# Both layer norms of the third layer's attention: VectorE makes a shift column, ScalarE scales the rows

## What was changed

In this stage both norms become `RowNorm`, which the first layer's stages use already. VectorE still takes the statistics, but then makes only a shift column, minus mean times factor, one small instruction for a chunk; ScalarE applies factor and shift with four `activation` instructions. ScalarE does so for chunks 0 and 1 of the combination norm before its first other work, for the routing norm at step 5 of its order, and for the later combination chunks at step 6, ahead of the copy of the turned rows.

```diff
-                norm, normed = Norm(core, st, "n"), st.sem("normed")
+                norm, normed = Norm(core, st, "n") if softmax else RowNorm(core, st, "n"), st.sem("normed")
...
-            source = Combine(core, st, self.source) if self.source else None
+            source = Combine(core, st, self.source, by_act=True) if self.source else None
...
+                    def apply(c):
+                        norm.apply(act, route.rows(c), chunk(core.h, c), c).then_inc(normed, 1)
+
...
+                    if source:
+                        source.apply(act, 0)
+                        source.apply(act, 1)
                     for k in range(3):
                         ahead(0, k)
                     for n in range(NU + 3):
                         c, k = n // (2 * G), n % (2 * G)
                         if n < NU:
                             ahead(c + 1, k)
+                        if source and k == 6 and c + 2 < NCH:
+                            source.apply(act, c + 2)
+                        if not softmax and due("scale", c, k) is not None:
+                            apply(due("scale", c, k))
...
                     if route:
+                        if not softmax:
+                            apply(NCH - 1)
                         route.copy_pos(act, NCH - 2, ps_m[:, 1, :])
                         route.copy_x(act, NCH - 1, ps_m[:, 0, :])
...
                     def scale(c):
                         to = route.rows(c)
+                        if not softmax:
+                            norm.shift(dve, c)
+                            sc.tag(dve, c)
+                            return
...
                         last.then_inc(normed, 1)
-                        if not softmax:
-                            sc.tag(dve, c)
...
+    def apply(self, act, c):
+        self.norm.apply(act, chunk(self.core.x, c), chunk(self.core.h, c), c).then_inc(self.ready, 1)
+
     def scale(self, dve, c):
+        if self.by_act:
+            self.norm.shift(dve, c)
+            return
         self.norm.scale(dve, chunk(self.core.x, c), chunk(self.core.h, c), c, c % 2).then_inc(self.ready, 1)
```

More of the change, by code:

```diff
@@ L1795, in _ @@
                         if route and not softmax and b % G == 2 and c >= 1:
-                            norm.rstd(pool, c - 1, (c - 1) % 2)
+                            norm.rstd(pool, c - 1)
                         if source and b % G == 2 and c + 2 < NCH:
@@ L1815, in _ @@
                     elif route:
-                        norm.rstd(pool, NCH - 1, 1)
+                        norm.rstd(pool, NCH - 1)
                 @block.vector
@@ L1909, in statistics @@
                         dve.wait_ge(sem["out"], c + 1 if self.wo else G * (c + 1))
-                        norm.statistics(dve, chunk(stream, c), c, c % 2)
+                        if softmax:
+                            norm.statistics(dve, chunk(stream, c), c, c % 2)
+                        else:
+                            norm.statistics(dve, chunk(stream, c), c)
                     def scale(c):
                         to = route.rows(c)
+                        if not softmax:
+                            norm.shift(dve, c)
+                            sc.tag(dve, c)
+                            return
                         if self.norm_rows:
@@ L2633, with __init__ @@
     AHEAD = 4
-    def __init__(self, core, st, r, add=None):
+    def __init__(self, core, st, r, add=None, by_act=False):
+        self.by_act = by_act
         self.core, self.nc, self.r, self.add = core, core.nc, r, add
@@ L2640, in __init__ @@
         self.added, self.used, self.ready = (st.sem(n) for n in ("added", "used", "ready"))
-        self.norm = Norm(core, st, "c")
+        self.norm = RowNorm(core, st, "c") if by_act else Norm(core, st, "c")
     def fetch(self, sp, c):
@@ L2659, in gpsimd @@
     def gpsimd(self, pool, c):
-        self.norm.rstd(pool, c, c % 2)
+        if self.by_act:
+            self.norm.rstd(pool, c)
+        else:
+            self.norm.rstd(pool, c, c % 2)
     def rows(self, dve, c, ks):
@@ L2679, in statistics @@
         dve.wait_ge(self.used, self.per * (c + 1))
-        self.norm.statistics(dve, chunk(self.core.h, c), c, c % 2)
+        if self.by_act:
+            self.norm.statistics(dve, chunk(self.core.h, c), c)
+        else:
+            self.norm.statistics(dve, chunk(self.core.h, c), c, c % 2)
+    def apply(self, act, c):
+        self.norm.apply(act, chunk(self.core.x, c), chunk(self.core.h, c), c).then_inc(self.ready, 1)
     def scale(self, dve, c):
+        if self.by_act:
+            self.norm.shift(dve, c)
+            return
         self.norm.scale(dve, chunk(self.core.x, c), chunk(self.core.h, c), c, c % 2).then_inc(self.ready, 1)
```

## The program it belongs to

```python
def _layernorm(x, axis=-1, eps=1e-05):
    m = jnp.mean(x, axis=axis, keepdims=True)
    v = jnp.var(x, axis=axis, keepdims=True)
    return (x - m) / jnp.sqrt(v + eps)
...
h = h + _L2_ffn_ref(_layernorm(h), ...)      # top-2 experts, weighted sum
h = h + _L3_attn_ref(_layernorm(h), ...)     # causal linear attention with decay, times silu gate
h = h + _L3_ffn_ref(_layernorm(h), ...)      # router (top 4 of 16), routed and shared experts
```

## The kernel as it stood

| what | before |
|---|---|
| time, median of 3 runs | 3379.4 us (3369.47 to 3380.34) |
| profiled execution: time, span | 3378.78 us, 3376.6 us |
| busy over the span: PE, DVE, ACT, POOL | 74%, 55%, 36%, 45% |
| stretch 2657 to 2855 us, idle of DVE before `l3a_pr` (L1877), put down to PE `l3a_ps_o` (L1552) | 52.7 us, 25 times |
| same stretch, idle of PE before `l3a_ps_m` (L2095), put down to DVE `x` (L638) | 7.5 us, 5 times, 1.9 at most |
| 24 us, from 2733 to 2757: PE, DVE, ACT, POOL busy | 21.21, 19.17, 4.80, 12.54 us |
| granted TensorE clock from 2733 to 2757, and from 2757 to 2781 | 0.84, 0.78 of full |

### One profiled run, no edit

How to read it: one execution, slowest core, us unless ns; L and a number is a source line. 1 busy time by engine, 2 the same in 40 slices (tenths; PEclk the granted TensorE clock), 3 DMA queues, 4 the chain that set the end, 5 groups by cost and what they waited for, 6 DMA issues and landing times. The chain is left out here.

```text
span 3376.6 us, 48465 instructions
## 1 busy us (share of the span) xinstructions
PE 2491.3 (74%) x14025; PEld 1933.5 (57%) x14025; DVE 1846.2 (55%) x5474; ACT 1219.5 (36%) x2765; POOL 1520.3 (45%) x1434
## 2 busy tenths in 40 slices
PE   0089899999969949964669873995245598689993
PEld 0056665756647749961447672674234466469992
DVE  8868889787635631128835614677456466301114
ACT  0134334242456625533236541442011112335551
POOL 4356666675431345542111343343757146505552
PEclk9999999999989969986779886887566777899996
DMA  9699900000000137740000061000144211127775
GB/s 142 129 108 121 94 1 10 0 1 10 1 14 16 33 97 212 213 140 14 13 18 17 22 197 58 13 13 5 50 132 131 66 41 45 52 70 226 222 228 157
DMA packets 301222, 264.53 MB, mean 78 GB/s; under 512 B 49737, under 2 KB 263664, under 8 KB 300785
## 3 DMA queue, kind: packets, MB, share of 16 engines
q1 hardware_dynamic: 273456, 220.30, 30.5%
q0 software_dynamic: 23360, 39.95, 3.7%
q10 hardware_dynamic: 4224, 2.10, 0.2%
HBM read 170.55 MB, written 90.33 MB: 77 GB/s over the span
## 5 line engine op out<-in xcount | busy, mean ns | idle before, releaser
L1292 PE MATMUL l0a_ps_a<-s_zb,l0a_w 128*128 128x512 f32 x512 | 244.3, 603 | 13.6 <-DVE l0a_mid L1161 13.3
L986 POOL TENSOR_TENSOR l0a_spec<-l0a_prods 128x1024 f32<-128x1024 f32 x64 | 166.6, 2604 | 150.0 <-DVE l0a_prods L910 149.9
L2600 POOL DMA_INDIRECT returned<-l3f_ex_yout,l3f_ex_back x158 | 155.2, 982 | 65.7 <-issue 65.3
L1304 PEld LDWEIGHTS l0a_ps_o<-l0a_w,l0a_mid 128*128 128x128 f32 x1024 | 132.1, 191 | 66.0 <-issue 49.5
L2514 ACT ACTIVATE l3f_ex_mid<-l3f_ex_ps_u,l3f_ex_weights 128x256 f32<-128x256 f32 x316 | 124.0, 475 | 108.2 <-PE l3f_ex_ps_u L2471 108.1
L910 DVE TENSOR_TENSOR l0a_prods<-l0a_ps_a,s_kf 128x1024 f32<-128x1024 f32 x128 | 150.6, 1218 | 18.8 <-PE l0a_ps_a L820 9.5
L2531 DVE TENSOR_SCALAR l3f_ex_back<-l3f_ex_xin 128x2 int32<-128x2 f32 x79 | 13.4, 170 | 269.4 <-PE l3f_ex_ps_o L2481 269.4
L2367 POOL DMA_INDIRECT slots_in<-l_staged,l_to x128 | 126.8, 990 | 69.5 <-issue 68.9
L2481 PEld LDWEIGHTS l3f_ex_ps_o<-l3f_ex_weights,l3f_ex_mid 128*128 128x128 f32 x1264 | 153.4, 192 | 4.2
L2481 PE MATMUL l3f_ex_ps_o<-l3f_ex_weights,l3f_ex_mid 128*128 128x128 f32 x1264 | 153.8, 275 | 0.0
L2471 PE MATMUL l3f_ex_ps_u<-l3f_ex_xt,l3f_ex_weights 128*128 128x256 f32 x632 | 151.1, 382 | 0.0
(11 more groups left out here) (670 smaller groups left out, 6938.2 us busy)
## 6 DMA issues: line engine op xcount, KB each, us to landing
l3f_ex_weights<-in_L_ffn_packed_dram SPq DMA_DIRECT2D x79, 514.0 KB
l0f_ex_weights<-in_L_ffn_packed_dram SPq DMA_DIRECT2D x64, 514.0 KB
slots_in<-zero SPq DMA_DIRECT2D x1, 24897.0 KB, 217.4
l1f_ex_weights<-in_L_ffn_packed_dram SPq DMA_DIRECT2D x23, 514.0 KB
l3f_ex_xin<-slots_in SPq DMA_DIRECT2D x79, 129.0 KB
slots_in<-zero SPq DMA_DIRECT2D x1, 8256.0 KB, 84.7
l0f_ex_xin<-slots_in SPq DMA_DIRECT2D x64, 129.0 KB
returned<-zero SPq DMA_DIRECT2D x1, 8192.0 KB, 106.9
```

The source lines that it names most:

```text
L986: nc.gpsimd.tensor_tensor(self.spec[:, k, :, :, :].rearrange("p m g n -> p m (g n)"), pairs[:, :, 0, :], pairs[:, :, 1, :], ALU.add).then_ ...
L1292: last = nc.tensor.matmul(self.ps_u[:, t, part, :], self.w1[:, col:col + P], self.xt[:, i % 2, :], start=True, stop=True)
L1304: last = nc.tensor.matmul(self.ps_o[:, i % 2, P * g:P * g + P], self.mid[:, i % 2, m, P * g:P * g + P], self.w2[:, m, :], start=(m == 0), ...
L2600: nc.gpsimd.indirect_dma_start(core.returned[0:last_row + 1, :], bass.IndirectOffsetOnAxis(back[:, k, t:t + 1], 0), yout[:, k, t, :], None ...
```

## On the chip

The edit hardly moved the run time (-0.17%).

The kernel after takes 3367.47 us (median of 20 runs) against 3374.38 us before (20 runs; lowest single times 3360.24 and 3364.84 us). The ratio is 0.9983, with a 95% interval from 0.9976 to 0.9989: 4 to 8 us faster. One of the 20 runs of the kernel after took 13483.82 us, four times as long as the others; the ratio and its interval leave it out, and without it the median is 3367.18 us. The forecast was 3382 us, slower by 0.1% than the 3379.4 us that were known of the kernel before.

What follows compares the result with a forecast made beforehand. TensorE and VectorE were taken to set the pace in turns, TensorE waiting for the routing norm's rows. On 3379.4 us, +2.2 (head) +1.4 (last two turns) -0.7 (seven turns), about +3, gave 3382 us, range 3369 to 3391.

Steps and rivals of the forecast that it cites:

- no gain on the path: Middle chunk, way to the routing norm's rows: ready at about 2750.3 us, against 2750.4 before.
- seven turns at 0.1 us each: TensorE's turns of the routing norm's rows: seven come 0.1 us sooner, -0.7 us in the sum.
- 2748.18: Middle chunk: time in us until which VectorE's shift for the combination norm waits for GpSimd's factor.
- the 0.4 for two shifts and the passing on: Middle chunk, ahead of ScalarE's routing rows: VectorE's two shifts and the passing on take some 0.4 us, an estimate.
- the starting value: Whole kernel: the 3379.4 us known of the kernel before, on which the forecast was built.
- the other side: Slower case: rows 0.7 us late in seven turns, doubled by TensorE's lower clock, 3392 us; chance of over 0.3% slower 0.15.
- VectorE's relief: Each chunk: 2.1 us of scalings leave VectorE, which then waits longer for TensorE, where it stood 2.08 us already.
- the head: Stage start: ScalarE scales chunk 1 before copying turned chunk 0; copy at 2649.3 instead of 2647.08, 2.2 us later.
- the end: Last two routing norms, no combination norm beside them: 1.63 plus 0.2 stands for 1.1, 0.7 us later each.

## Afterwards

### Why the prediction was wrong

**The main cause.** The change made the routing norm's rows ready 0.2 us sooner, and this shortened the time for which TensorE is granted only half its clock around the turn of those rows (their transposition on TensorE, once in each of the eight chunks). From the first to the sixth turn the granted clock rose from 0.76 to 0.85 and the time fell from 137.28 to 121.52 us, with the same products; each of the five gaps between turns took 23.2 to 26.1 us instead of 26.0 to 30.4. Time multiplied by granted clock, an estimate of the same stretch at full clock throughout, is 104 us before and 103 after: the clock carries the gain. The variants agree: 102 to 104 us for four of them, 110 with the routing norm alone on ScalarE, whose waits were longer in themselves, and 114 with unused products, which make up 11.5 of it. Keeping TensorE busy with ten such products while it waits, in the kernel before, shows it by experiment: 0.96 granted and 3363.4 instead of 3375.71 us, though the wait ahead of the turn became no shorter. That 0.2 us are enough shows in the kernel after with one unused activation put ahead of the rows: they came 0.22 us later, and the kernel took 3375.25 us, against 3375.71 before.

The Trainium skill, "TensorE: Matmul & The Clock Gate", section "What's actually happening", says that a gate passes half or all of the engine's clock pulses by how busy the engine has lately been; the trace agrees, with two levels (two 128x512 score products take 1.10 or 2.07 us) and with the run that filled the waits.

**Step that failed: "no gain on the path".** The prediction put the rows at 2750.3 instead of 2750.4 us and counted seven turns at 0.1 us each, -0.7 us. In the traces the first two turns wait 1.49 and 1.48 us instead of 1.71 each, 0.2 sooner: the way was read right, within 0.1 us. (Its own terms, 2748.18, 0.4 and 1.63, add up to 2750.2; the 0.4 for two shifts and the passing on was an estimate, and the trace shows 0.30, from 2773.08 to 2773.38. The sum also has nine turns, seven sooner and two later, where there are eight.) The error was to price the 0.2 us by its own length. It measured -15.8 us over the five gaps in the profiled executions, and -6.9 us for the whole kernel in the medians. A delay of 0.22 us, put back ahead of the rows, took the whole kernel from 0.9983 of before to 1.0005.

**Part of the miss is the starting value.** The forecast was built on 3379.4 us, a median of 3 runs; 20 runs gave 3374.38. Of the 14.5 us between forecast and measurement 5.0 lie there, and 9.5 in the change itself: +2.6 forecast, -6.9 measured.

**The clock was seen, but only on the other side.** The prediction let a later turn lengthen the stretch at half clock, as the way to a slower kernel, and gave a sooner turn no such return. The runs show both sides: with the routing norm alone on ScalarE the first two turns waited 2.44 us, the granted clock from first to sixth turn was 0.72, and the kernel took 3396.27 us, 22 more than before; with VectorE's two norms only exchanged in order the first two turns waited 0.23 us, the clock was 0.90, and it took 3364.3 us, 10 less.

**Right: VectorE's relief is not what pays.** The prediction let the freed VectorE only wait longer for TensorE. With the 2.1 us a chunk put back on VectorE as unused work the kernel took 3369.89 us, still 0.9986 of before (0.9975 to 0.9998); the exchange of order gained with no relief at all. VectorE waited 1.84 us for TensorE behind its shifts in a middle chunk.

**Right: the head.** A loss of 2.2 us was forecast, since ScalarE scales chunk 1 before it copies the turned chunk 0; first load to first scores went from 29.61 to 31.80 us. All four profiles with the combination norm on ScalarE lie between 31.80 and 32.43, the four without between 29.51 and 29.71. From there to the first turn another 1.0 us went in this pair of profiles, which no run explains.

**Half right: the end.** The last two turns were to come 0.7 us later each, since nothing of the combination norm stands beside them. They wait 1.87 and 3.37 us before, 2.45 and 4.09 after, 0.6 and 0.7 more as forecast. Yet from the sixth to the eighth turn it took 33.82 us instead of 33.96: behind the seventh turn TensorE was back at full clock sooner (sixteen value products in 1.94 us instead of 3.57).

**The parts do not add.** The combination norm alone on ScalarE gives 0.9955 of the time before, the routing norm alone 1.0058; the full change 0.9983. The gain comes with the combination norm: VectorE's four scalings of it no longer stand ahead of the routing rows. Moving the routing norm gives part of it back, since four rows take 1.65 us on ScalarE and 1.1 on VectorE: the first turn waits 0.76 us without that move and 1.49 with it.

**What stays open.** The profiled stage got 12.7 us shorter, the medians 6.9. The start of the stage differed by 3.7 us between the two profiled executions, and stages with nearly the same waits took different times (130.15 us from first to sixth turn with VectorE's load put back, 121.52 without), so a single profile carries some luck of the clock. Over the eight profiles that start differs by 8.4 us, as much as the medians that are compared here; whether a variant shifts it as such, ahead of the stage, no run tells. Why 0.2 us brings the full clock back several us sooner (in one chunk after 7.0 us instead of 13.5), and why the clock falls at the turn in some chunks, and in others already at an idle time of 0.54 us just ahead of it, no run here settles.

### What to carry to other kernels

Where TensorE stands for some 2 us once in each round and its next products last twice as long, a few tenths of a microsecond on what it waits for cannot be priced by their length alone: look at the granted clock behind the wait and how long it takes to return. Before work is moved to another engine, see which instruction of the queue stands ahead of the one that TensorE waits for; exchanging two lines on VectorE gained at least as much here (0.9966 of the time before, 0.9952 to 0.998) as moving both norms (0.9983, 0.9976 to 0.9989). Filling such a wait with products that nobody uses gained about as much as the exchange (0.9967).

### What the runs showed of the hardware

A shift of 0.22 us in when TensorE's data come moved the kernel's median by about 7 us. TensorE's granted clock fell to half around waits of 1.7 us, and also around one of 0.54 us, and stayed there for 7.0 to 13.5 us in one and the same chunk of two kernels. And in the head of the stage, four scalings on VectorE took 4.08 us, instead of 1.11, while GpSimd cleared a buffer; the longest of them took 3.50 us, about as long as the clearing. The timeline of before:

```profile
2648.25 3.51 POOL L1785 MEMSET l3a_spread<- 128x4096 f32 x1
2648.34 4.08 DVE L638 TENSOR_SCALAR x<-h,l3a_cmv,l3a_crs 128x128 f32<-128x128 f32 x4 [1.12 <-POOL l3a_crs L631]
```

And of after, where ScalarE has the same rows:

```profile
2650.95 3.51 POOL L1797 MEMSET l3a_spread<- 128x4096 f32 x1
...
2651.23 1.65 ACT L705 ACTIVATE x<-h,l3a_cshifts,l3a_crs 128x128 f32<-128x128 f32 x4 [1.02 <-DVE l3a_cshifts L697]
```

On ScalarE the same four rows took their usual 1.65 us beside the same clearing. The Trainium skill, "SBUF — State Buffer", section "Terms", says that VectorE and GpSimd arbitrate for one pair of ports, that the loser blocks, and that ScalarE has its own; the 4.08 and 1.65 us agree.
